# Sums of squares of one projection on ScalarE, and a convolution input read from a moved copy

**Profile.** How to read it: one execution, slowest core, us unless ns; L and a number is a source line. 1 busy time by engine, 2 the same in 40 slices (tenths; PEclk the granted TensorE clock), 3 DMA queues, 4 the chain that set the end, 5 groups by cost and what they waited for, 6 DMA issues and landing times. The chain is left out here.

```text
span 2628.8 us, 50563 instructions; the slowest of 8 cores (2623.9 to 2628.8 us)
## 1 busy us (share of the span) xinstructions
PE 2447.6 (93%) x18284; PEld 1027.9 (39%) x18284; DVE 2363.7 (90%) x3494; ACT 1926.6 (73%) x3416; POOL 2132.1 (81%) x1217
## 2 busy tenths in 40 slices
PE   4899989999999999999999999999999999799996
PEld 1333333333333333333333333333333333276664
DVE  4688889999999999999999999999999999889995
ACT  3666667777777777777777777777777776477774
POOL 5677879999999999999999999999999996644444
PEclk8999999999999999999999999999999999999998
DMA  8989898777777777777778878777777772445522
GB/s 203 267 232 248 225 250 198 188 191 193 192 191 191 193 191 191 191 190 190 188 193 197 197 197 196 194 194 191 187 190 191 192 187 91 161 134 197 197 99 99
DMA packets 82094, 498.62 MB, mean 190 GB/s; under 512 B 9848, under 2 KB 18092, under 8 KB 67756
## 3 DMA queue, kind: packets, MB, share of 16 engines
q1 hardware_dynamic: 81844, 495.31, 72.4%
HBM read 437.27 MB, written 51.69 MB: 186 GB/s over the span
## 5 line engine op out<-in xcount | busy, mean ns | idle before, releaser
L355 POOL TENSOR_TENSOR arena<-arena 128x896 f32<-128x896 f32 x440 | 920.2, 2091 | 254.5 <-ACT arena L612 254.1
L537 POOL TENSOR_TENSOR arena<-arena 128x896 f16<-128x896 f32 x448 | 857.6, 1915 | 28.0 <-ACT arena L630 23.1
L952 PE MATMUL banks<-arena,cw_all 64*128 64x448 f16 x7056 | 745.8, 353 | 40.7 <-DVE arena L771 34.9
L589 ACT ACTIVATE arena<-arena 128x896 f32<-128x896 f32 x448 | 426.0, 951 | 410.0 <-DVE arena L771 410.0
L771 DVE TENSOR_TENSOR arena<-arena,banks 128x896 f32<-128x896 f32 x448 | 480.9, 1074 | 60.1 <-PE banks L952 43.7
L967 PE MATMUL banks<-arena,wc_h 128*128 128x448 f16 x1792 | 487.4, 354 | 35.7 <-POOL arena L537 31.6
L788 DVE BATCH_NORM_STATS2 arena<-banks 128x6 f32<-128x448 f32 x896 | 516.2, 617 | 3.8 <-PE banks L967 3.7
L952 PEld LDWEIGHTS banks<-arena,cw_all 64*128 64x128 f16 x7056 | 320.8, 94 | 446.1 <-issue 143.8
L779 DVE TENSOR_TENSOR arena<-arena,banks 128x896 f32<-128x896 f32 x448 | 483.5, 1079 | 2.6 <-PE banks L939 0.5
L984 PE MATMUL banks<-arena,sel_pair 128*32 128x448 f32 x896 | 429.7, 562 | 35.2 <-DVE arena L355 17.9
L612 ACT ACTIVATE arena<-arena 128x896 f32<-128x896 f32 x448 | 425.3, 950 | 32.8 <-DMA arena<-x 24.8
(11 more groups left out here) (129 smaller groups left out, 2789.5 us busy)
## 6 DMA issues: line engine op xcount, KB each, us to landing
arena<-x SPq DMA_DIRECT2D x64, 1792.0 KB, 10.9
arena<-x SPq DMA_DIRECT2D x124, 784.0 KB, 18.9
arena<-x SPq DMA_DIRECT2D x64, 1344.0 KB, 15.6
arena<-x SPq DMA_DIRECT2D x132, 448.0 KB, 12.9
arena<-x SPq DMA_DIRECT2D x124, 336.0 KB, 16.0
x_dram<-arena SPq DMA_DIRECT2D x8, 3136.0 KB, 22.3
arena<-x_dram SPq DMA_DIRECT2D x4, 6272.0 KB, 22.8
out_x<-arena SPq DMA_DIRECT2D x4, 6272.0 KB, 20.1
```

Source lines behind the costliest of these rows:

```text
L355: eng.tensor_tensor(low, low, two_steps(k + TN, up_at(t)), ALU.add).then_inc(s_fold, 1)
L537: pool.tensor_tensor(ul[:, t.n % 3], xs[:, t.pair % XSLOTS, :, TN * t.g:TN * (t.g + 1)], uh[:, t.n % 3], ALU.subtract).then_inc(s_ul, 1)
L589: act.activation(x1sq[:, t.n % 2], xs[:, t.pair % XSLOTS, :, TN * t.g:TN * (t.g + 1)], ACT.Square).then_inc(s_sq1, 1)
L952: return pe.matmul(dst, w[half, tap, :], xhl[half, t.n % XHSLOTS, a, :, tap:tap + width], start=first, stop=last)
```

**Timings so far.**

| | before |
|---|---|
| median of 3 runs | 2632.01 us |
| profiled execution, its own time | 2630.67 us |
| span of its slowest core | 2628.8 us |
| PE (TensorE) busy | 2447.6 us (93%) |
| DVE (VectorE) busy | 2363.7 us (90%) |
| POOL (GpSimd) busy | 2132.1 us (81%) |
| ACT (ScalarE) busy | 1926.6 us (73%) |
| mean granted clock of TensorE | 0.984 |

**Computes.**

```python
def reference(x, W_conv, W, V, gamma, beta):          # x: 128 x 128 x 56 x 56
    # channel norm, then fold the two halves of the channels, roll by one
    # column, pad by one column, 3 taps along the width, roll by one row
    x = x + conv(ln_channels(x), W_conv)
    t = tokens(x)                                     # (B, 3136, 128)
    Wx = einsum('bti,hi->bth', ln_tokens(t), W)
    flat = Wx.reshape(B * T, H)
    mean, var = mean(flat, axis=0), var(flat, axis=0) # over all 128 images
    Wx = (flat - mean) * rsqrt(var + 1e-5) * gamma + beta
    y[t] = sigmoid(Wx[:, t] + y[t - 1] @ V.T)         # scan over the tokens
    return x + image(y)
```

**Change tried.** The second image's sum of squares is taken by ScalarE with an accumulating Square of its PSUM bank, behind the cast of the normalized tokens. The sum of all normalized tokens is taken by an accumulating form of the second normalization, and the mean of the projection follows at the end from one matmul with the summed tokens; the first image keeps its `bn_stats`. The host hands in a second copy of the images, rolled by one row and one column, and the convolution reads that one: the wrapped column's copy, the wrapped row's copy, the split spread and the narrower third tap are gone. Rows of the convolution's input lie 57 elements apart with a zero between them.

```diff
-PADW = W + 2
+ROWP = W + 1
+XHW = ROWS * ROWP + 2
-        xhl = carve(XHSLOTS * 2 * ROWS * PADW // 2).bitcast(F16).rearrange("p (k a r w) -> p k a r w", ...)
+        xhl = carve(XHSLOTS * 2 * XHW // 2).bitcast(F16).rearrange("p (k a n) -> p k a n", ...)
+        def padded(t, a):
+            return xhl[:, t.n % XHSLOTS, a, 0:ROWS * ROWP].rearrange("p (r w) -> p r w", w=ROWP)[:, :, 1:ROWP]
 # SyncE: folded and upper are loaded from the rolled copy, xs from the images
-                at_least(sp, s_xn, (p - PLSLOTS) * TPI + min(last + 1, TPI))
+                at_least(sp, s_xn, (p - PLSLOTS) * TPI + last)
-                                 pair_tokens(p)[i, 0:HALF, first * TN:last * TN])
+                                 pair_tokens(rb, p)[i, 0:HALF, first * TN:last * TN])
 # ScalarE tick
-                t = Step(j, LAG_WRAP)
-                if t.live:
-                    act.wait_ge(s_xl, t.n + 1)
-                    v = xhl[:, t.n % XHSLOTS]
-                    act.copy(v[:, :, :, 1:2], v[:, :, :, PADW - 1:PADW]).then_inc(s_wrap, 1)
...
-                    act.copy(xhl[:, t.n % XHSLOTS, 0, :, 2:PADW], normed(t)).then_inc(s_xh, 1)
+                    act.copy(padded(t, 0), normed(t)).then_inc(s_xh, 1)
+                t = Step(j, LAG_STATS)
+                if t.live:
+                    turn, k = t.n // (AGG * TPI), t.n % (AGG * TPI)
+                    if k == 0:
+                        at_least(act, s_turn, turn - 1)
+                    act.wait_ge(s_z, 2 * (t.n + 1))
+                    ins = act.activation(zbank[1][:, 0:TN], zbank[1][:, 0:TN], ACT.Square,
+                                         accum_out=zpart[:, turn % 2, 1, k:k + 1])
+                    ins.then_inc(s_zsq, 1)
...
-                t = Step(j, LAG_SUMS)
-                if t.live and t.g == TPI - 1:
-                    act.wait_ge(s_fold, t.n + 1)
-                    low = folded[:, t.pair % PLSLOTS]
-                    act.copy(low[:, 0:1, :], low[:, H:H + 1, :]).then_inc(s_wrapped_row, 1)
 # VectorE: normalize, second_norm, batch_stats
-                dve.wait_ge(s_fold, (t.pair + 1) * TPI)
-                dve.wait_ge(s_wrapped_row, t.pair + 1)
-                dve.tensor_tensor(normed(t), folded[:, t.pair % PLSLOTS, ROWS * t.g:ROWS * (t.g + 1), :],
-                                  normed(t), ALU.mult).then_inc(s_xn, 1)
+                dve.wait_ge(s_fold, t.n + 1)
+                dve.tensor_tensor(rbank[:, 0:TN], folded[:, t.pair % PLSLOTS, TN * t.g:TN * (t.g + 1)],
+                                  rbank[:, 0:TN], ALU.mult).then_inc(s_xn, 1)
...
-                dve.tensor_tensor(v, v, ubank[:, :, 0:TN], ALU.mult).then_inc(s_u, 1)
+                ins = dve.scalar_tensor_tensor(v, v, 1.0, ubank[:, :, 0:TN], ALU.mult, ALU.mult,
+                                               accum_out=zpart[:, turn % 2, 0, at:at + 1])
+                ins.then_inc(s_u, 1)
...
-                for i in range(2):
-                    dve.wait_ge(s_z, 2 * t.n + i + 1)
-                    dve.bn_stats(zstat[:, 2 * at + i, :], zbank[i][:, 0:TN]).then_inc(s_bn, 1)
+                dve.wait_ge(s_z, 2 * t.n + 1)
+                dve.bn_stats(zstat[:, at, :], zbank[0][:, 0:TN]).then_inc(s_bn, 1)
...
+            def join_sums(turn):
+                dve.wait_ge(s_zsq, (turn + 1) * AGG * TPI)
+                dve.wait_ge(s_u, (turn + 1) * AGG * TPI)
+                dve.tensor_reduce(zturn[:, :, turn:turn + 1], zpart[:, turn % 2], mybir.AxisListType.X, ALU.add).then_inc(s_turn, 1)
...
                     join_first(tz)
+                    if tz.n % (AGG * TPI) == 1 and tz.n > 1:
+                        join_sums(tz.n // (AGG * TPI) - 1)
 # VectorE after pass A: 10 steps of closing arithmetic in place of 2
 # TensorE
-                rows = rstd[(t.pair + 1) % 2]
-                pe.matmul(rbank[:, 0:W], pick_pair[:, (t.g - 1) % TPI, :], rows[:, TN - W:TN], start=True, stop=True)
-                pe.matmul(rbank[:, W:TN], pick_pair[:, t.g, :], rows[:, 0:TN - W], start=True, stop=True).then_inc(s_rb, 1)
+                pe.matmul(rbank[:, 0:TN], pick_pair[:, t.g, :], rstd[(t.pair + 1) % 2][:, :],
+                          start=True, stop=True).then_inc(s_rb, 1)
...
-                    width = W - 1 if tap == 2 else W
...
-                    return pe.matmul(dst, w[half, tap, :], xhl[half, t.n % XHSLOTS, a, :, tap:tap + width], start=first, stop=last)
-                pe.wait_ge(s_wrap, t.n + 1)
+                    rows = xhl[half, t.n % XHSLOTS, a, tap:tap + ROWS * ROWP].rearrange("p (r w) -> p r w", w=ROWP)[:, :, 0:W]
+                    return pe.matmul(cbank[:, i, 0:TN], w[half, tap, :], rows, start=first, stop=last)
+                pe.wait_ge(s_xl, t.n + 1)
...
-                at_least(pe, s_bn, 2 * (t.n - 1) + i + 1)
+                at_least(pe, s_zsq if i else s_bn, t.n)
```

More of the change, by code:

```diff
@@ L42 @@
 LAG_NORM = 13
-LAG_WRAP = 14
 LAG_CONV = 14
@@ L122, in norm_round, with metaformer_layer @@
     return (n if 0 < n <= ROUNDS else None), at
-def metaformer_layer(nc, xb, conv_w, ffn_w, ffn_v, gamma, beta, out):
+def metaformer_layer(nc, xb, rb, conv_w, ffn_w, ffn_v, gamma, beta, out):
     x1_dram = nc.dram_tensor("x1_dram", (OWN, C, TOK), F32).ap()
@@ L132, in metaformer_layer, with pair_tokens @@
     out_tok = out.rearrange("b c h w -> c b (h w)")
-    def pair_tokens(pair):
+    def pair_tokens(blocks, pair):
         first = 2 * (pair % OWN_PAIRS)
-        return xb[pair // OWN_PAIRS][first:first + 2].rearrange("b c h w -> b c (h w)")
+        return blocks[pair // OWN_PAIRS][first:first + 2].rearrange("b c h w -> b c (h w)")
     with ExitStack() as ctx:
@@ L159, in metaformer_layer @@
         FOLDED = taken[0]
-        folded = carve(PLSLOTS * (H + 1) * W).rearrange("p (s r w) -> p s r w", s=PLSLOTS, w=W)
+        folded = carve(PLSLOTS * TOK).rearrange("p (s t) -> p s t", s=PLSLOTS)
         UPPER = taken[0]
@@ L166, in metaformer_layer @@
         ul = carve(3 * 2 * TN // 2).bitcast(F16).rearrange("p (k i t) -> p k i t", k=3, i=2)
-        zstat = carve(AGG * TPI * 2 * 6).rearrange("p (n k) -> p n k", k=6)
-        zturn = carve(TURNS * 3).rearrange("p (n k) -> p n k", k=3)
+        zstat = carve(AGG * TPI * 6).rearrange("p (n k) -> p n k", k=6)
+        zpart = carve(2 * 2 * AGG * TPI).rearrange("p (b k n) -> p b k n", b=2, k=2)
+        zturn = carve(2 * TURNS).rearrange("p (k n) -> p k n", k=2)
+        zfirst = carve(2 * TURNS).rearrange("p (n k) -> p n k", k=2)
         x1sq = carve(2 * 2 * TN).rearrange("p (k i t) -> p k i t", k=2, i=2)
@@ L175, in metaformer_layer @@
         cw = carve(TAPS * 128).rearrange("p (l k) -> p l k", l=TAPS)
-        xhl = carve(XHSLOTS * 2 * ROWS * PADW // 2).bitcast(F16).rearrange("p (k a r w) -> p k a r w", k=XHSLOTS, a=2, w=PADW)
-        XS1 = 4 * TN + (PLSLOTS * (H + 1) + PUSLOTS * H) * W + 2 * TOK
+        xhl = carve(XHSLOTS * 2 * XHW // 2).bitcast(F16).rearrange("p (k a n) -> p k a n", k=XHSLOTS, a=2)
+        XS1 = 4 * TN + (PLSLOTS + PUSLOTS) * TOK + 2 * TOK
         taken[0] = 0
@@ L231, in metaformer_layer @@
         v_nat = sb("v_nat", [128, 128])
+        wc_t = sb("wc_t", [128, 128])
         v_t = sb("v_t", [128, 128])
@@ L247, in metaformer_layer @@
         vec = sb("vec", [128, 16])
+        zsum = sb("zsum", [128, 2])
         zmv = sb("zmv", [128, 2])
@@ L270, in metaformer_layer @@
         s_fold = sem("folded_and_squares_joined")
-        s_wrapped_row = sem("last_row_in_front")
         s_sum0 = sem("step_summed")
@@ L281, in metaformer_layer @@
         s_xn = sem("normed_ready")
-        s_wrap = sem("wrapped_ready")
         s_xh = sem("normed_high_ready")
@@ L293, in metaformer_layer @@
         s_z = sem("z_ready")
-        s_bn = sem("z_stats_ready")
+        s_bn = sem("z_first_stats_ready")
+        s_zsq = sem("z_second_squares_summed")
+        s_zmean = sem("z_mean_product")
+        s_turn = sem("turn_sums_ready")
         s_agg = sem("turn_stats_ready")
@@ L336, in normed @@
             return rbank[:, 0:TN].rearrange("p (r w) -> p r w", w=W)
+        def padded(t, a):
+            return xhl[:, t.n % XHSLOTS, a, 0:ROWS * ROWP].rearrange("p (r w) -> p r w", w=ROWP)[:, :, 1:ROWP]
         def low_at(t):
-            return FOLDED + (t.pair % PLSLOTS * (H + 1) + ROWS * t.g + 1) * W
+            return FOLDED + t.pair % PLSLOTS * TOK + TN * t.g
         def up_at(t):
@@ L361, in load_lower @@
             def load_lower(p, first, last):
-                at_least(sp, s_xn, (p - PLSLOTS) * TPI + min(last + 1, TPI))
+                at_least(sp, s_xn, (p - PLSLOTS) * TPI + last)
                 k = first // XPART
                 for i in range(2):
-                    dst = folded[HALF * i:HALF * (i + 1), p % PLSLOTS, 1:H + 1, :].rearrange("p r w -> p (r w)")
+                    dst = folded[HALF * i:HALF * (i + 1), p % PLSLOTS, :]
                     sp.dma_start(dst[:, first * TN:last * TN],
```

(99 more changed lines are left out.)

**Effect.** New time over old: 1.0223, so slower.

The changed kernel is slower: its time is 1.0223 of the time before (95% interval 1.0202 to 1.0244). Its profiled execution took 2684.16 us against 2630.67 before, with a span of 2682.4 against 2628.8 us. Its plain median, 2704.43 us over 5 runs, holds runs in which a die ran at a lower granted clock; the ratio leaves disturbed runs out.

A forecast was written before the change was run, and what follows sets the result against it. VectorE and TensorE were taken to bound the long stage, GpSimd close behind; a tick falling from 4.81 to 4.62 us saves 0.19 x 448 = 85 us, closing arithmetic adds 1, giving 2548 us, range 2512 to 2600.

The forecast's parts named there:

- The pipeline falls from VectorE's pace to that of TensorE and GpSimd: Long stage of 448 steps: VectorE's busy time falls to 3.92 us, the tick from 4.81 to 4.62 us, 85 us less.
- The square was estimated at 0.52 us: ScalarE, each tick: the added 448-column square with a sum costs as much as the cast of the same size.
- the way to the other side: GpSimd, waiting for later squares each tick, loses 0.5 us on its 4.40: tick 4.90, time 2672 us; slower overall 0.07.
- Nearly free: Second normalization, each tick: the sum added to it costs almost nothing; no size given.
- the loads keep their bytes: Loads of the kernel: the change leaves the number of bytes they move as it was.
- The closing arithmetic: End of the kernel: the longer arithmetic there adds 1 us.
- a third of 0.27: Each tick of the long stage: a third of TensorE's average 0.27 us wait is given back, as GpSimd's fold starts later.

**Why the prediction was wrong.**

I forecast 2548 us, and the kernel's runs start at 2682.5 us. The main cause of the slowdown is a collision that I did not see. Seven ticks of the pipeline make a round, and once in each round VectorE's clamp of the variance (a tensor_scalar that keeps it from falling below a floor) stood still until GpSimd's fold, its add of the two halves of the channels, was done. It took 1.66 us in every steady round after the change and 0.61 on average before, and the round became 0.96 us longer (34.62 against 33.66). With only the clamp written in a form that also puts out its accumulator, it took 0.65 us from the same start under the same fold, and the round fell back to 33.63 us. The page "SBUF — State Buffer" of the Trainium skill says in its section "Who interferes with whom" that VectorE's tensor_scalar can need a port pair that it shares with GpSimd, and not in that form. The trace agrees with both: the plain form ended 0.25 us behind the fold in all 43 rounds, and the other took 0.65 us in all 45. The second form also had its two constants in the other order, so that the accumulator output is what ended the wait is the page's account and not separated by a run.

The removed statistics instruction made the clamp start about 0.53 us earlier, and ScalarE's new square, ahead of the square that feeds the fold, made the fold start later. Before, the clamp began with 0.25 and 0.47 us of the fold left in turn; after, always with 1.41 us. With the square at the end of the tick it was 0.87 us, and the clamp took 1.12.

Point by point:

- "The pipeline falls from VectorE's pace to that of TensorE and GpSimd", 0.19 us less in each of 448 ticks. This is the step that failed. It would have failed without the collision too: with the clamp's wait gone the kernel took 2629.7 us (2618.5 at the lowest), and with the square at the end of the tick as well 2601.1. The busy shares of 91 to 96% of TensorE, VectorE and GpSimd looked like throughput limits, and VectorE was taken for the engine that sets the pace of every tick. In fact a saving of VectorE's shortened a round at one serial passage and next to nothing elsewhere: in the tick of the variance steps VectorE does those, the statistics and the clamp ahead of the add of the convolution, then come ScalarE's squares, then GpSimd's fold, with GpSimd idle for 2.05 us. Outside that gap and a shorter one of 0.6 us ahead of the fold before it, GpSimd worked back to back, so a lighter VectorE had no idle time of GpSimd to remove there. Cutting the second image's statistics in that tick alone (with the clamp in the form that doesn't wait) shortened a round by 0.40 us. Cutting them in the six other ticks, 2.8 us of VectorE's time a round, shortened it by 0.05. So VectorE's 0.6 us counted once a round, not seven times: the forecast was 1.3 us a round, and about 0.5 was there to be had, an estimate from the 0.40 that a cut of 0.46 gave.
- What was there was given back on the same passage. The square was estimated at 0.52 us; it took 0.53 and 0.19 more for reading its accumulator, and it shifted the work behind it by 0.55 us. With the clamp's wait gone, the round was 33.63 us, that is, where it was before (33.66).
- The later squares, with GpSimd waiting for them, were named as the way to the other side, with a tick of 4.90 us. The tick came out at 34.62 / 7 = 4.95 us, and GpSimd's wait is where the time shows: 3.6 us a round where it was 2.7. That the number comes close is partly luck, since it was to come from the later squares in every tick. The square's place is the smaller part of the cause: moved to the end of the tick, with the clamp not waiting, it was worth 0.25 us a round, the clamp's wait 0.99.
- "Nearly free" for the sum on the second normalization was right: 1078 ns as before (1079), and 79 ns for the accumulator read. That the loads keep their bytes was right too (437.27 MB read from HBM in both kernels), and the rolled copy without the half on statistics changed nothing (ratio 0.9989, interval 0.9968 to 1.001).
- The closing arithmetic was put at 1 us more. The part behind the last clamp grew by 3 us; what of that is the arithmetic was not separated.
- A slip in the sum: 4.54 us and a third of 0.27 make a tick of 4.63 us and not 4.62, which would have given about 2552 us. It changes nothing above.

Still open: with both repairs, the clamp in the form that doesn't wait and the new square at the end of ScalarE's tick, the kernel took 2601 us, and GpSimd idled 2.5 us a round ahead of the fold. At that place of the square TensorE waited 1.1 us a round for it; a place between the two was not tried.

**What to carry to other kernels.**

A busy share of over 90% on three engines says little about which of them a saving helps: find the stretch in a period where the others idle, and count a saving only as often as it falls there. When instructions move against each other in time, look at every VectorE instruction that runs beside one of GpSimd, also those that the change leaves alone; the clamp's wait showed as a longer instruction (1.66 us) and not as idle time, so compare the minimum, median and maximum of each group. Price an accumulating ScalarE instruction with its accumulator read.

**What the runs showed of the hardware.**

- A tensor_scalar of 64x448 float32 that began under a GpSimd instruction with 1.41 us left took 1.66 us, with 0.87 left 1.12 us, with 0.47 left 0.72 us, so it ended 0.25 us behind GpSimd's each time. The form with an accumulator output took 0.65 to 0.67 us wherever it began, and 0.07 for the read. The plain form was as short as 0.43 us (in the run with the rolled copy and the statistics of before), so the form that can be faster was the dearer one beside a busy GpSimd.
- The accumulator read took 190 ns on ScalarE and 79 ns on VectorE.
- The pipeline repeated the same collision in every round: in 43 rounds the clamp took between 1650 and 1667 ns.
